# A graph network's kernel: the two halves of the node update interleaved over pairs, and one of four one-hot matrices of the gathers built by ScalarE

**Profiler page.** The page is one execution under the profiler, slowest core; times in us unless marked ns, Lnnn a source line. Parts: engine busy times, 40 slices in busy tenths (PEclk is TensorE's granted clock), DMA queues, the critical chain, the costliest instruction groups (busy, mean ns, idle before and its releaser), DMA issues. The chain is left out here.

```text
span 14085.6 us, 337885 instructions
## 1 busy us (share of the span) xinstructions
PE 9890.3 (70%) x81849; PEld 8558.1 (61%) x82552; DVE 9661.8 (69%) x39557; ACT 4801.4 (34%) x8979; POOL 6248.3 (44%) x6544
## 2 busy tenths in 40 slices
PE   2511555555555554799999999688888888888884
PEld 1311444444444443699999998577777767766663
DVE  7999666666666664455555555455599975559998
ACT  1300333333333332577777777544400012220000
POOL 0211777777777776323222232000077730007774
PEclk9755666666666665899999999899999999999997
DMA  4350333333333333344444443366677787863335
GB/s 143 96 158 8 61 62 61 61 61 61 61 62 61 61 62 45 87 116 115 115 115 115 116 115 110 108 192 191 186 204 204 205 137 95 94 92 103 102 103 89
DMA packets 1900254, 1490.56 MB, mean 106 GB/s; under 512 B 593919, under 2 KB 1704191, under 8 KB 1900023
## 3 DMA queue, kind: packets, MB, share of 16 engines
q1 hardware_dynamic: 1530231, 768.12, 22.2%
q0 software_dynamic: 313472, 683.21, 21.9%
q10 hardware_dynamic: 56448, 37.89, 0.9%
HBM read 866.89 MB, written 621.66 MB: 106 GB/s over the span
## 5 line engine op out<-in xcount | busy, mean ns | idle before, releaser
L719 POOL DMA_INDIRECT rec<-edge_dr,ixr x3328 | 3157.1, 949 | 1316.2 <-issue 893.5
L823 PE MATMUL ps<-ident_b,hot_d 128*128 128x128 bf16 x3328 | 447.6, 279 | 2078.4 <-DVE dup L769 2074.2
L1098 POOL DMA_INDIRECT big_a<-row_dr,wix x960 | 907.2, 945 | 2160.4 <-PE ps_e L1228 2132.1
L798 ACT ACTIVATE turned<-ps 128x1024 bf16<-128x1024 bf16 x832 | 851.2, 1023 | 2970.8 <-PE ps L825 2885.6
L823 PEld LDWEIGHTS ps<-ident_b,hot_d 128*128 128x128 bf16 x3328 | 252.6, 119 | 2277.2 <-DVE dup L769 2211.3
L1571 POOL DMA_INDIRECT big_a<-hop_dr,j_wix x960 | 954.4, 994 | 1513.8 <-issue 1332.5
L1571 POOL DMA_INDIRECT big_a<-hop_dr,g_wix x960 | 922.1, 961 | 1497.1 <-DVE g_wix L1578 1160.5
L840 PE MATMUL ps<-big_a,turned 128*128 x9984 | 1404.4, 294 | 0.0
L1633 PE MATMUL g_ps<-big_a,g_hot 128*128 128x128 f32 x7680 | 1104.5, 288 | 170.3 <-DVE g_hot L1592 96.4
L1635 PE MATMUL j_ps<-j_hot,big_a 128*65 128x128 f32 x7680 | 1038.8, 279 | 253.9 <-DVE j_hot L1592 143.0
L1592 DVE TENSOR_SCALAR j_hot<-iota_n,f_rel,f_w 128x128 f32<-128x128 f32 x3840 | 1168.7, 377 | 17.3 <-PE j_ps L1635 16.4
(11 more groups left out here) (330 smaller groups left out, 22443.6 us busy)
## 6 DMA issues: line engine op xcount, KB each, us to landing
row_dr<-rows SPq DMA_DIRECT2D x832, 260.0 KB
hop_dr<-big_a SPq DMA_DIRECT2D x832, 256.0 KB, 2.4
hop_dr<-big_a SPq DMA_DIRECT2D x832, 130.0 KB, 9.9
big_a<-p_dr SPq DMA_DIRECT2D x960, 96.0 KB, 1.9
ring<-in_edges SPq DMA_DIRECT2D x202, 320.0 KB, 3.4
rec<-edge_dr,ixr POOLq DMA_INDIRECT x3328
edge_dr<-ring SPq DMA_DIRECT2D x101, 320.0 KB, 3.8
big_a<-row_dr,wix POOLq DMA_INDIRECT x960
```

The source lines that it names most:

```text
L719: pool.indirect_dma_start(rec[:, r, t, :], None, edge_dr, bass.IndirectOffsetOnAxis(ap=ixr[:, r, t:t + 1], axis=0)).then_inc(s_rec[r], 16)
L798: act.activation(turned_sb[:, r % 2, :, :], turned_ps[r % 2], ACT.Copy).then_inc(s_cp, 1)
L823: pe.transpose(turned_ps[u][:, 0, t * P:(t + 1) * P], hot[:, u, t, :], ident_b[:, :])
L1098: pool.indirect_dma_start(gat[:, r, :, :].rearrange("p t w -> p (t w)"), None, row_dr, bass.IndirectOffsetOnAxis(ap=wix[:, r:r + 1], axis= ...
```

**Starting point.**

- time of the profiled execution: 14087.23 us
- its span: 14085.6 us
- TensorE busy: 9890.3 us (70%)
- VectorE busy: 9661.8 us (69%)
- ScalarE busy: 4801.4 us (34%)
- GpSimd busy: 6248.3 us (44%)
- update: first and last copy of the transposed sums: 8778.3 and 9023.1 us
- gathers `g`, first and last DMA issue: 10193.5 and 11451.4 us
- gathers `j`, first and last DMA issue: 12649.0 and 13919.6 us

**Task.**

```python
# layer 0, per node, after the edges' messages were summed into agg
node_input = jnp.concatenate([x, agg], axis=-1)
update = silu(node_input @ nW1 + nb1) @ nW2 + nb2
x = x0 + (x + update)                      # x0: the rows before the layer norm
# layer 1
h = jnp.maximum(layernorm(x), 0.0)
for hop in range(2):
    agg = h @ W[hop]
    for _ in range(hop + 1):
        agg = segment_sum(edge_attr[:, None] * agg[col], row)   # and the same for deg
    y = agg / deg + b[hop]
    outs.append(where(y < 0, 0, y) + sigmoid(y @ fc + bf) * where(y > 0, 0, y))
x = x + concatenate(outs, axis=1)
```

**Change tried.** In the update the tile `x1` becomes two tiles. Every engine's program is cut in a first half (to the sums of `x1`) and a second half (norm, third product), and the loop body `both` runs the first half of pair i beside the second half of pair i-1. The second half has semaphores and PSUM banks of its own, and the copy of the sums goes from ScalarE to VectorE. In the gathers VectorE builds three of a window's four one-hots; ScalarE builds the fourth as Abs(rel - iota), Relu(1 - that), and a Copy scaled by the weight, with the three passes staggered over windows. Removed bodies of the update's `pair` functions are those shown above and are left out here.

```diff
-            x1 = sb("x1", [P, 2, 4, D], stack=st)
+            x1 = [big_a[:, 6144 + 1024 * c:7168 + 1024 * c].rearrange("p (u t f) -> p u t f", u=2, t=4) for c in range(2)]
...
+            s_pn, s_tn, s_sum = sem("u_normed_products"), sem("u_normed_copied"), sem("u_sums")
...
-                        wait(sp, s_x1, (i * 2 + u) - 1)
+                        wait(sp, s_xa, (i * 2 + u) - 1)
...
+            def in_pairs(eng, first, both, second):
+                first(0)
+                both(1, 0, 1, False)
+                both(2, 1, 0, False)
+                with eng.Fori(1, PAIRS // 2 - 1) as m:
+                    both(m * 2 + 1, m, 1, False)
+                    both(m * 2 + 2, m + 1, 0, False)
+                both(PAIRS - 2, PAIRS // 2 - 1, 1, False)
+                both(PAIRS - 1, PAIRS // 2, 0, True)
+                second(PAIRS - 1, 0)
             @block.vector
             def _(v):
                 v.wait_ge(s_w, 32)
-                def pair(i):
+                def part(i):
                     for u in range(2):
                         v.wait_ge(s_nd[u], i * 16 + 16)
+                        v.wait_ge(s_pe, after(i, 4, 1, u))
                         v.tensor_tensor(u1[:, u, :, :], bank(u, 1), nd[:, u, :, 0:D], ALU.add).then_inc(s_u1, 1)
+                def sums(i):
+                    for u in range(2):
+                        v.tensor_copy(sums0[:, u, :, :], big_b[:, bass.ds(i * 8 + 4 * u, 4), :]).then_inc(s_sum, 1)
+                def whole(i, half, c):
+                    for u in range(2):
+                        v.wait_ge(s_pe, after(i, 4, 3, u))
+                        wait(v, s_out[c][u], half * 16)
+                        v.tensor_tensor(x1[c][:, u, :, :], bank(u, 1), nd[:, u, :, D:2 * D], ALU.add).then_inc(s_xa, 1)
+                    for u in range(2):
+                        v.wait_ge(s_xa, i * 2 + u + 1)
+                        v.tensor_tensor(x1[c][:, u, :, :], x1[c][:, u, :, :], bu[:, :].unsqueeze(1).to_broadcast([P, 4, D]), ALU.add).then_inc(s_x1, 1)
+                    for u in range(2):
+                        v.wait_ge(s_x1, i * 2 + u + 1)
                         for t in range(4):
+                            v.bn_stats(stats[:, u, t, :], x1[c][:, u, t, :]).then_inc(s_st, 1)
                     v.wait_ge(s_st, i * 8 + 8)
                     v.sem_inc(s_turn_v2, 1)
                     for u in range(2):
                         for t in range(4):
                             v.bn_aggr(mv[:, u, t, :], stats[:, u, t, :]).then_inc(s_mv, 1)
+                def norm(j):
+                    v.wait_ge(s_sd2, j + 1)
                     v.reciprocal(rstd[:, :, :], sd[:, :, :]).then_inc(s_rs, 1)
+                    v.wait_ge(s_rs, j + 1)
                     v.scalar_tensor_tensor(out=nmr[:, :, :], in0=mv[:, :, :, 0], scalar=-1.0, in1=rstd[:, :, :],
                                            op0=ALU.mult, op1=ALU.mult).then_inc(s_nm, 1)
+                def hop_rows(j):
+                    for u in range(2):
+                        v.wait_ge(s_pn, after(j, 2, 1, u))
+                        v.tensor_copy(big_b[:, bass.ds(j * 8 + 4 * u, 4), :], bank(u, 3)).then_inc(s_hop, 1)
+                def first(i):
+                    sums(i)
+                    part(i)
+                    sums(i + 1)
+                    whole(i, 0, 0)
+                def both(i, half, c, last):
+                    part(i)
+                    norm(i - 1)
+                    if not last:
+                        sums(i + 1)
+                    v.wait_ge(s_nm, i)
+                    whole(i, half, c)
+                    hop_rows(i - 1)
+                def second(j, c):
+                    norm(j)
+                    hop_rows(j)
+                in_pairs(v, first, both, second)
             @block.scalar
             def _(act):
                 def copied(i, u, step, into, b):
+                    act.wait_ge(s_pe, after(i, 4, step, u))
                     act.activation(into[:, u, :, :], bank(u, b), ACT.Copy).then_inc(s_t, 1)
+                def silu(i):
+                    for u in range(2):
+                        act.wait_ge(s_u1, i * 2 + u + 1)
+                        act.activation(u2[:, u, :, :], u1[:, u, :, :], ACT.Silu).then_inc(s_u2, 1)
+                def std(j):
+                    act.wait_ge(s_mv, j * 8 + 8)
+                    act.activation(sd[:, :, :], mv[:, :, :, 1], ACT.Sqrt, bias=eps[:, :]).then_inc(s_sd2, 1)
+                def normed(j, c):
+                    act.wait_ge(s_nm, j + 1)
+                    for u in range(2):
+                        for t in range(4):
+                            act.activation(h2[:, u, t, :], x1[c][:, u, t, :], ACT.Relu, bias=nmr[:, u, t:t + 1],
+                                           scale=rstd[:, u, t:t + 1]).then_inc(s_h2, 1)
+                    for u in range(2):
+                        act.wait_ge(s_pn, after(j, 2, 0, u))
+                        act.activation(t3[:, u, :, :], bank(u, 2), ACT.Copy).then_inc(s_tn, 1)
+                def first(i):
                     for u in range(2):
                         copied(i, u, 0, t1, 0)
+                    silu(i)
+                    for u in range(2):
+                        copied(i, u, 2, t2, 0)
+                def both(i, half, c, last):
+                    for u in range(2):
+                        copied(i, u, 0, t1, 0)
+                    std(i - 1)
+                    silu(i)
+                    for u in range(2):
+                        copied(i, u, 2, t2, 0)
+                    normed(i - 1, 1 - c)
+                def second(j, c):
+                    std(j)
+                    normed(j, c)
+                in_pairs(act, first, both, second)
             @block.tensor
             def _(pe):
                 pe.wait_ge(s_w, 32)
+                def summed(i):
+                    for u in range(2):
+                        pe.wait_ge(s_sum, i * 2 + u + 1)
+                        transposed(u, 0, sums0, s_pe)
+                def transposed(u, b, rows, s):
                     for t in range(4):
                         last = pe.transpose(bank(u, b)[:, t, :], rows[:, u, t, :], ident[:, :])
+                    last.then_inc(s, 1)
+                def products(u, b, lhsT, w, s):
                     for t in range(4):
                         last = pe.matmul(bank(u, b)[:, t, :], lhsT[:, u, t, :], wu[:, w * D:(w + 1) * D], start=True, stop=True)
+                    last.then_inc(s, 1)
+                def part(i, last):
+                    for u in range(2):
+                        pe.wait_ge(s_t, after(i, 2, 0, u))
+                        wait(pe, s_xa, i * 2 + u - 1)
+                        products(u, 1, t1, 0, s_pe)
+                    for u in range(2):
+                        pe.wait_ge(s_u2, i * 2 + u + 1)
+                        transposed(u, 0, u2, s_pe)
+                    for u in range(2):
+                        pe.wait_ge(s_t, after(i, 2, 1, u))
+                        products(u, 1, t2, 1, s_pe)
+                    if not last:
+                        summed(i + 1)
+                def normed(j):
+                    for u in range(2):
+                        pe.wait_ge(s_h2, j * 8 + 4 * u + 4)
+                        transposed(u, 2, h2, s_pn)
+                    for u in range(2):
+                        pe.wait_ge(s_tn, j * 2 + u + 1)
+                        wait(pe, s_hop, j * 2 + u - 1)
+                        products(u, 3, t3, 2, s_pn)
+                def first(i):
+                    summed(i)
+                    part(i, False)
+                def both(i, half, c, last):
+                    part(i, last)
+                    normed(i - 1)
+                def second(j, c):
+                    normed(j)
+                in_pairs(pe, first, both, second)
...
+                off = sb(name + "_off", [P, 2, P], stack=st)
+                is_ = sb(name + "_is", [P, 2, P], stack=st)
+                one = sb(name + "_one", [P, 1], stack=st)
...
-                        for t in range(R):
+                        for t in range(R - 1):
                             v.tensor_scalar(hot[:, r % RING, t, :], iota_n[:, :], f_rel[:, bass.ds(k, 1), t], f_w[:, bass.ds(k, 1), t],
                                             ALU.is_equal, ALU.mult).then_inc(s_hot, 1)
...
+                @block.scalar
+                def _(act):
+                    act.wait_ge(s_one, 1)
+                    def distance(k, r):
+                        wait(act, s_is, k - 1)
+                        act.activation(off[:, r % 2, :], iota_n[:, :], ACT.Abs, bias=f_rel[:, bass.ds(k, 1), R - 1], scale=-1.0).then_inc(s_off, 1)
+                    def equal(k, r):
+                        act.wait_ge(s_off, k + 1)
+                        wait(act, s_last, k - 1)
+                        act.activation(is_[:, r % 2, :], off[:, r % 2, :], ACT.Relu, bias=one[:, 0:1], scale=-1.0).then_inc(s_is, 1)
+                    def weight(k, r):
```

(99 more changed lines are left out.)

19 lines of the change are left out of this document (removed).

**Effect.** The kernel now needs 1.0% less time.

The changed kernel takes 13936.07 us (13932.70 to 13941.81, 4 runs) against 14085.86 us before (14081.89 to 14089.16, 4 runs): ratio 0.9895, 95% interval 0.9883 to 0.9906, about 150 us less. The forecast was 13928 us.

A forecast was written before the change was run, and what follows sets the result against it. The prediction took the update's serial chain and the gathers' VectorE pace as stages that nothing overlaps, with GpSimd's issue as the gathers' next floor: 14088 - 70 - 90, about 13928 us, range 13870 to 14060.

The forecast's parts named there:

- 70 (update): Update stage: two halves in flight shorten a pair from about 20.4 us to 14 to 15; about 70 us saved.
- 90 (gathers): Both gathers: one one-hot less on VectorE, GpSimd's issue as floor; at most 120 us together, 90 us counted.
- the pair's new length: Update: a pair with two halves in flight takes 14 to 15 us, ScalarE or TensorE setting it.
- new floor: Gathers: GpSimd, with nothing to wait for, issues a gather every 0.95 + 0.30 = 1.25 us.
- the old pace of 1.31 us a window: Gathers g before the change: 1257.9/959 = 1.31 us a window, said to be set by VectorE.
- the forecast's 0.07 us x 960: Gathers j: the most to be saved by going from 1.325 us a window to GpSimd's 1.25.
- the other way: Gathers: ScalarE's passes take 1.42 us a window, losing 190 us; kernel about 14210 us; slower by over 0.2%: chance 0.10.
- The 0.40 us of the norm pass: Gathers: ScalarE's norm pass with scale and bias, 41.4/104 us, used to put three passes at most 1.2 us a window.
- the 1.03 that the forecast had worked out from rows: Gathers: VectorE's time a window with one one-hot less, about 1.03 us.

**Why the prediction was right, and where its terms were off.**

The forecast was 14088 - 70 (update) - 90 (gathers) = 13928 us; the kernel took 13936.07. The sum is close by luck: the update gave 40 us more than its term and the gathers 51 us less, and the two misses nearly cancel.

**The main cause of the 150 us** is the overlap of the update's halves. The stage went from 269.8 to 159.8 us, 110 of the 146 us between the two profiled spans. With the halves put back in turn and all else left changed, a pair took 18.18 us instead of 11.06, and the kernel was only 65 us faster than before instead of 150. With the update's change alone, it was 109 us faster.

**Update, mechanism right, size too small (70 forecast, 110 measured).** The forecast said that a pair was a serial chain of 20.4 us and that ScalarE or TensorE would set it with two halves in flight. That is what the trace shows: over 12 pairs ScalarE was busy for 117.19 of 132.7 us and TensorE for 109.38, and ScalarE's pieces stood almost end to end. The mis-sized term was the pair's new length, 14 to 15 us forecast, 11.06 measured. The forecast had ScalarE's own work at about 11 us, TensorE's at 11 to 12, and put three to four on top without a row for them. ScalarE's own work was about 10 us, and with another half to work on its waits were all but filled: the marked ones in a pair were 0.23 and 0.26 us. TensorE's was about 9 us and not 12.1 (145.11/12) as before, and that goes with a second thing that the forecast left out, though the wait stood in its rows. TensorE stood idle for 7 us a pair before, its granted clock over the stage was 0.75, and behind the wait four transposes took 1.12 instead of 0.66 us and 16 products 3.62 instead of 2.04, at a granted clock of 0.50, the lower of its two levels. With the overlap the clock is 0.95. Filling the wait of the old kernel with 56 unused transposes held it at 0.99 and took 2.1 us off each pair, 29 us off the kernel; with 32 of them, which ended 3.3 us before the wait did, nothing was gained. The Trainium skill, TensorE: Matmul & The Clock Gate, section "What's actually happening", says that the throttled state is the default and activity releases it; the trace agrees, with a granted clock of 0.75 over these pairs without the filler and 0.99 with it. How much of the overlap's 7.1 us a pair comes through the clock was not separated in the overlapped kernel itself; in the old one it was worth 2.1.

**Gathers, floor right, size too large (90 forecast, 39 measured).** The forecast named GpSimd's issue of a gather every 1.25 us as the new floor, at most 120 us below the old pace, and counted 90. The two gather stages gave 25.9 and 12.8 us. GpSimd is the floor: with every second gather left out and the other engines' work kept, a window fell to 1.06 us (VectorE set the pace then; its one-hots waited for 1.0 us in all of g) and the kernel by about another 470 us, while one more one-hot taken off VectorE moved gathers g from 1232.0 to 1232.9 us. The step that failed is the old pace of 1.31 us a window, read as an average over the stage and put down to VectorE alone. That average holds a start of ten intervals (about 2.1 us each) and an end of 65 (1.58 us each, with the DMA engines' share at 0.98), which the change left as they were. Between them the old kernel ran at 1.283 us in g, so only 0.03 us x 884 intervals, about 26 us, lay above GpSimd's 1.25, 18 of them in eight long intervals; they came off (1.254 now). And VectorE did not set that pace alone: 713 of the 959 intervals between issues in g were already within 0.02 us of GpSimd's 1.25. VectorE was busy for 98% of the time, which looked like the one limit; but GpSimd, whose busy share was 76%, was just as full, since 0.30 us between two issues are not counted as busy. In j, moreover, GpSimd's issue takes longer beside VectorE's one-hots: 994 ns with four of them, 980 with three, 948 with two. So j's middle stood at 1.298 us with four and 1.284 with three, and the forecast's 0.07 us x 960 wasn't there to be had.

**ScalarE's three passes.** The forecast put them at up to 1.2 us a window and named a loss of 190 us through them as the other way. They took 390, 386 and 401 ns each. One began about 0.3 us after the other where nothing held it, so the three kept the engine busy for 1.00 us a window (963.86 us in 959 windows), and they fitted into the 1.06 us window of the run with half of the gathers. The Trainium skill, ScalarE: Activation LUTs, section "What ACT_TABLE_LOAD costs", puts an ACTIVATE with one pointer operand at 280 ns + 0.833 ns a column, an estimate of 387 ns for 128 columns, with 93 ns of it overlapped by the next. The trace agrees: the two passes with a bias from a tile took 390 and 386 ns and a next one began 0.3 us later; the third, with its scale from a tile, took 401. The 0.40 us of the norm pass, on which the forecast leaned, carries two such operands (480 ns) and is too dear for these.

**What to carry to other kernels.**

In a stage that is a chain of short steps on three engines, interleaving it with itself can be worth more than shortening its steps: here it gave 7.1 us of a pair's 20.4, the moved copy and the second tile 2.2 without it, and unused work that held TensorE's clock up 2.1 in the old kernel. The new length is the fullest engine's own work and little more: 11.06 us with about 10 of ScalarE's.

Before relieving the engine with 98% busy, look at the intervals between starts on the others. An engine whose intervals stand at the length they have with nothing to wait for is as full as the busy one, whatever its share; two limits that lie together give only the difference between them. Take that difference from the middle of the stage: an average over its first and last issues (1.31 us here) holds a start and an end that the change may not touch, and the middle ran at 1.283.

**What the runs showed of the hardware that was not expected.**

- 56 transposes whose result is unused made the kernel 29 us faster; 32 made no difference. The same four transposes took 0.66 us after 0.67 us of idleness and 1.12 us after 3.29 us.
- The mean of GpSimd's issue of an indirect DMA went with what VectorE did beside it: 994, 980 and 948 ns on average in gathers j with four, three and two one-hots, and only 961, 953 and 949 ns in gathers g. Why the two gathers differ stays open.
- ScalarE's passes of 128 columns show 386 to 401 ns each and 1.18 us a window when their busy times by line are added, but two passes overlap: the engine was busy for 1.00 us a window, and a triple fits into a window of 1.06 us.
- In the last 65 windows of each gather a window takes 1.58 us in both kernels and in g and j alike, with the DMA engines' share at 0.92 to 0.98 in g while they move 157 GB/s; ahead of it they moved 203 GB/s in g at a share of 0.71. The cause stays open.
- With half as many gathers beside them, VectorE's one-hots of g took 340 ns on average instead of 371, and it built three of them and added a window's sums in 1.06 us, close to the 1.03 that the forecast had worked out from rows.
